# Value products of a cross-attention kernel issued as two matmuls of 256 moving columns in place of one of 512

## The chip, the core and the metric

The kernel runs on one core of a Trainium2 chip. The metric is the device time in microseconds of one execution, taken as the median of several runs. One more execution is taken with the hardware profiler; all rows below come from that one.

## What is computed

The input `x` has 8 batches of 128 tokens of width 512. It goes through a cross attention with 32 heads of width 128 and then through a linear layer whose weights are decoded from 4-bit codes.

```python
def _L0_xattn_ref(hidden_states, key_value_states, attention_mask, position_bias, ln_weight, w_q, w_k, w_v, w_out):
    x = _rmsnorm(hidden_states, ln_weight)
    h_q = (x @ w_q.T).reshape(b, lq, H, DH)
    h_k = (key_value_states @ w_k.T).reshape(b, lk, H, DH)
    h_v = (key_value_states @ w_v.T).reshape(b, lk, H, DH)
    score = jnp.einsum('bqhd,bkhd->bhqk', h_q, h_k)
    score = score + position_bias[None]
    score = softmax over keys, masked
    attn = jnp.einsum('bhqk,bkhd->bqhd', score, h_v).reshape(b, lq, H * DH)
    return hidden_states + attn @ w_out.T

x = x + _L0_xattn_ref(_layernorm(x), ctx_4096, mask, ...)
x = x + _L0_ffn_ref(_layernorm(x), ...)
```

The change concerns `h_v` alone, the values: for each batch the 128 context tokens (width 512) times a slice of `w_v`.

## The kernel before

The 32 heads are worked in 8 groups of 4. Queries, keys, values, the output product and the last linear layer are split products: each fp32 operand is kept as a high part and a low part of type fp32r, and a product is the sum of high x high, high x low and low x high, three matmuls for each 128-wide chunk of the contraction. The width of 512 has four chunks (C = 4), so a projection of 512 columns is 12 matmuls into one PSUM bank. The function `three` (L815 issues its matmuls) does this; a pair's first entry is the stationary operand (128x128, loaded as weights ahead of every matmul), the second the moving one. Scores (L862), attention (L922) and transposes (L868, L875, L903) run on plain fp32 operands.

For the values, `value_pairs(b)` gives the context tokens of batch b (`ctx_hi`, `ctx_lo`) as the stationary operand and the `w_v` slice of a group (`wv_hi`, `wv_lo`, four heads side by side, G * DH = 512 columns) as the moving one. The name in a row of the profile, `proj_ps<-wv_hi,ctx_hi`, has the moving operand first. `values(n, bank, b)` waits until the bank of two products before has been drained, makes the 12 matmuls and counts `proj_done` once. ScalarE (`drain`, L442) copies the bank of 512 columns to `v`.

TensorE's order is written out by hand. Ahead of the loop: a warm-up, the first keys, four LoRA products with 16 rows (L891), the value product of batch 0 (which calls `three` directly, with a wait inside), the values of batches 1 to 3, keys, the values of batches 4 to 7 with transposes of x between them, queries. Beside this GpSimd (L379, L382, L371) forms the residual and the first biases. Then comes a loop of 7 passes over the groups 0 to 6 and, written out apart, the last group. In a pass, for each of four heads: scores, the queries of the next head, attention of the head before (which waits for `pT_loaded`, the DMA that brings the turned probabilities), the keys of the next head. After the second head come 8 output products; after the fourth, 8 value products of the next group alternate with 8 output products of 6 matmuls each. The last group makes no values; it is followed by the last output products and the last linear layer.

Of the kernel before, what the change touches and what calls it, by code (L numbers as in the profile page):

```python
# [10 lines left out]
C = D // P  # L11
H = 32
DH = 128
G = 4
# [57 lines left out]
def xattn_ffn(nc, x_d, ctx_d, mask_d, lnw_d, q_d, k_d, pos_d, wo_d, wv_d, codes_d, absmax_d, wa_d, wb_d, out_d):  # L72
    with ExitStack() as ctx:
# [3 lines left out]
        def sem(name):  # L77
            return ctx.enter_context(nc.semaphore(name))
# [104 lines left out]
        proj_done = sem("proj_done")  # L183
# [623 lines left out]
        def _(pe):  # L807
            def three(out, pairs, sem_done, wait=None):
                n = 3 * len(pairs)
                i = 0  # L810
                for c, ((l_hi, l_lo), (r_hi, r_lo)) in enumerate(pairs):
                    if wait:
                        wait(c)
                    for l, r in ((l_hi, r_hi), (l_hi, r_lo), (l_lo, r_hi)):
                        m = pe.matmul(out, l, r, start=(i == 0), stop=(i == n - 1))  # L815
                        i += 1
                m.then_inc(sem_done, 1)

            def proj_bank(n, bank):
                pe.wait_ge(proj_drained, n - PROJ_BANKS + 1)  # L820
                return proj_ps[bank][:, :]

            def value_pairs(b):
                at = slice(b * L, (b + 1) * L)
                return [((ctx_hi[:, c, at], ctx_lo[:, c, at]), (wv_hi[:, c, :], wv_lo[:, c, :])) for c in range(C)]

            def values(n, bank, b):
                three(proj_bank(n, bank), value_pairs(b), proj_done)

            def project(n, which, hf):  # L830
                a_hi, a_lo = ((xn_hi, xn_lo), (ctx_hi, ctx_lo))[which]
# [57 lines left out]
            for c in range(C):  # L889
                bank = proj_ps[1][:, :] if c == 0 else proj_bank(1 + c, (1 + c) % 2)  # L890
                pe.matmul(bank, wa[:, c * P:(c + 1) * P], wb, start=True, stop=True).then_inc(proj_done, 1)  # L891
            three(proj_bank(1 + C, 1), value_pairs(0), proj_done, wait=lambda c: pe.wait_ge(wv_lo_done, c + 1))
            for b in range(1, HB):
                values(1 + C + b, (1 + b) % 2, b)
# [11 lines left out]
            for b in range(HB, B):  # L906
                values(2 + C + b, b % 2, b)
                if b == B - 2:
                    transpose_x(0)
# [36 lines left out]
            def group(g, last):  # L946
                for j in range(1, G if last else G + 1):
                    h = G * g + j
                    n = PROJ_LOOP + PROJ_GROUP * g + 4 * (j - 1)
                    scores(h, n)  # L950
                    if last and j == G - 1:
                        for b in range(B):
                            if b in TURN_BEFORE:
                                turn(TURN_BEFORE.index(b))
                            output(g, 0, b, wo_hi, wo_lo)
                        pe.wait_ge(pT_loaded, 16 * NQ * NQ * h)
                        attend(g, j - 1, moved)
                        pe.wait_ge(last_pT_done, 2)
                        attend(g, j, lambda b: last_pT[:, b, :])
                        for b in range(B):  # L960
                            if b == FFN_TRANSPOSE_BEFORE:
                                ffn_transpose(0)
                            output(g, j, b, qk_hi, qk_lo)
                        continue
                    queries(n, h + 1)
                    pe.wait_ge(pT_loaded, 16 * NQ * NQ * h)
                    attend(g, j - 1, moved)
                    keys(n, h + 1)
                    if j == G:
                        pe.wait_ge(wv_lo_done, C * (g + 2))  # L970
                    if j % 2 == 0 and not last:
                        for b in range(B):
                            if j == G:
                                values(n + 4 + b, b % 2, b)
                            output(g, j - 2, b, wo_hi, wo_lo)
# [56 lines left out]
```

## Time and profile before

| | us |
|---|---|
| median of 3 runs | 871.59 (871.3 to 871.93) |
| profiled execution | 869.9 |
| its span, first to last instruction | 868.1 |
| TensorE busy in it | 857.5 |
| VectorE, ScalarE, GpSimd busy | 513.0, 340.3, 366.2 |
| mean granted TensorE clock | 0.998 of 2.4 GHz |

The engines work side by side, so their busy times don't add. PE is TensorE's matmuls and PEld its weight loads, which overlap them. A matmul's record is longer than the time it holds TensorE: the next one starts before it ends. So starts are compared with starts.

### The profile page before, as it was taken

Reading aid. Unit: us, or ns where it says so; the run is one execution under the profiler, and the core shown is the slowest. Engines: PE = TensorE matmul, PEld = TensorE weight load, DVE = VectorE, ACT = ScalarE, POOL = GpSimd, SP = SyncE. Lnnn points to the kernel's source line nnn. Section 1 sums busy time; section 2 is a strip of 40 time slices with the busy share of each in tenths; the row PEclk is TensorE's granted clock in tenths of the full one; section 3 lists DMA queues with packets and bytes.
Section 4 is the critical chain, followed back from the end, with each engine's and each line's share of the span. In section 5 each row is a group of like instructions: output and inputs, shape, how many; then the busy total and the mean of one; then the engine's idle time right before and its main releaser. Section 6 shows DMA issues by size and latency. Waiting matters only on the chain.

```text
span 868.1 us, 13682 instructions
## 1 busy us (share of the span) xinstructions
PE 857.5 (99%) x4292; PEld 723.9 (83%) x4292; DVE 513.0 (59%) x781; ACT 340.3 (39%) x939; POOL 366.2 (42%) x341
## 2 busy tenths in 40 slices
PE   9999999999999999999999999999999999999898
PEld 6887888888888888888888888888888888888786
DVE  5658682387615775176823867157751778328683
ACT  5346261253414444153622535135341436225332
POOL 0996272162704345043630627034450436408730
PEclk9999999999999999999999999999999999999999
DMA  8112331032310323013220323103230132202002
GB/s 314 52 42 83 105 102 52 0 107 71 102 34 23 112 68 107 4 50 114 80 71 0 104 74 97 39 19 112 59 112 12 47 104 61 78 0 65 25 13 86
DMA packets 52581, 60.79 MB, mean 70 GB/s; under 512 B 11312, under 2 KB 33456, under 8 KB 52432
## 3 DMA queue, kind: packets, MB, share of 16 engines
q1 hardware_dynamic: 52560, 60.54, 23.5%
q8 instruction: 10, 0.16, 0.1%
q14 instruction: 11, 0.09, 0.0%
HBM read 42.14 MB, written 2.10 MB: 51 GB/s over the span
## 4 chain that ended last, share of the span: by engine, by line
PE 82%; POOL 9%; DVE 3%; SPq 2%; issue 2%; DMA 1%; ACT 1%; POOLq 0%; DVEq 0%
PE proj_ps L815 49%; PE out_ps L815 21%; PE out_ps L922 6%; PE s_ps L862 5%; POOL scratch L379 2%; POOL scratch L402 2%; SPq L271 2%; POOL scratch L405 1%; POOL resid L382 1%; POOL bias L371 1%; DMA v<-ctx_dram 1%; DVE qk_lo L614 1%; DVE p L671 0%; DMA pT<-p_turned 0%; PE proj_ps L875 0%
## 5 line engine op out<-in xcount | busy, mean ns | idle before, releaser
L371 POOL TENSOR_TENSOR bias<-pos_raw,mask_add 128x1024 f32<-128x1024 f32 x32 | 69.0, 2155 | 396.5 <-DVE p L671 395.7
L709 DVE TENSOR_TENSOR resid<-out_ps,resid 128x512 f32<-128x512 f32 x136 | 92.2, 688 | 238.6 <-PE out_ps L815 238.6
L402 POOL TENSOR_SCALAR scratch<-codes 128x256 f32<-128x256 int32 x120 | 157.2, 1310 | 19.8 <-POOL scratch L405 16.3
L505 ACT ACTIVATE p_blocks<-p,neg_max 128x128 f32<-128x128 f32 x248 | 96.1, 389 | 136.0 <-DVE neg_max L673 136.0
L442 ACT ACTIVATE v<-proj_ps 128x512 f32<-128x512 f32 x64 | 38.3, 598 | 196.8 <-PE proj_ps L815 196.8
L614 DVE TENSOR_TENSOR qk_lo<-qk_raw,qk_hi 128x512 fp32r<-128x512 f32 x64 | 100.8, 1576 | 7.6 <-ACT qk_hi L442 7.6
L815 PE MATMUL proj_ps<-ctx_hi,qk_hi 128*128 128x512 f32 x256 | 103.2, 403 | 0.3 <-DVE ctx_lo L614 0.3
L815 PE MATMUL proj_ps<-xn_hi,qk_hi 128*128 128x512 f32 x256 | 102.5, 400 | 0.1
L815 PE MATMUL proj_ps<-wv_hi,ctx_hi 128*128 128x512 f32 x256 | 100.6, 393 | 0.0
L815 PE MATMUL proj_ps<-wv_lo,ctx_hi 128*128 128x512 f32 x256 | 100.2, 392 | 0.0
L815 PE MATMUL proj_ps<-ctx_hi,qk_lo 128*128 128x512 f32 x256 | 100.2, 391 | 0.0
L815 PE MATMUL proj_ps<-wv_hi,ctx_lo 128*128 128x512 f32 x256 | 100.1, 391 | 0.0
L815 PE MATMUL proj_ps<-ctx_lo,qk_hi 128*128 128x512 f32 x256 | 99.9, 390 | 0.0
L815 PE MATMUL proj_ps<-xn_hi,qk_lo 128*128 128x512 f32 x256 | 99.8, 390 | 0.0
L815 PE MATMUL proj_ps<-xn_lo,qk_hi 128*128 128x512 f32 x256 | 99.8, 390 | 0.0
L815 PE MATMUL out_ps<-wo_hi,attn_hi 128*128 128x512 f32 x240 | 93.6, 390 | 0.0
L815 PE MATMUL out_ps<-wo_hi,attn_lo 128*128 128x512 f32 x240 | 93.4, 389 | 0.0
L815 PE MATMUL out_ps<-wo_lo,attn_hi 128*128 128x512 f32 x240 | 93.4, 389 | 0.0
L405 POOL TENSOR_TENSOR scratch<-scratch 128x256 f32<-128x256 f32 x112 | 82.9, 741 | 20.5 <-POOL scratch L402 20.5
L442 ACT ACTIVATE kT<-proj_ps 128x512 f32<-128x512 f32 x64 | 38.3, 598 | 120.1 <-PE proj_ps L815 120.1
L922 PEld LDWEIGHTS out_ps<-pT,v 128*128 128x128 f32 x496 | 59.5, 191 | 7.6 <-issue 3.9
L862 PEld LDWEIGHTS s_ps<-kT,qT 128*128 128x128 f32 x512 | 63.1, 191 | 2.5
(111 smaller groups left out, 1445.1 us busy)
## 6 DMA issues: line engine op xcount, KB each, us to landing
pT<-p_turned SPq DMA_DIRECT2D x496, 32.0 KB, 1.8
qk_raw<-k_dram SPq DMA_DIRECT2D x32, 256.0 KB, 2.8
qk_raw<-q_dram SPq DMA_DIRECT2D x32, 256.0 KB, 2.7
wo_raw<-wo_dram SPq DMA_DIRECT2D x32, 256.0 KB, 2.8
wv_raw<-wv_dram SPq DMA_DIRECT2D x30, 256.0 KB, 3.5
resid<-x_dram SPq DMA_DIRECT2D x2, 1024.0 KB, 10.7
pos_raw<-pos_dram SPq DMA_DIRECT2D x32, 64.0 KB, 2.9
out_dram<-resid SPq DMA_DIRECT2D x8, 256.0 KB, 2.1
```

The source lines that it names most:

```text
L271: sp.dma_start(pT[Q * k:Q * (k + 1), i, :, :], p_turned[Q * i:Q * (i + 1), k, :, :]).then_inc(pT_loaded, 16)
L371: pool.tensor_tensor(bias[:, :, :], pos, mask_add[:, :, :], ALU.add).then_inc(bias_done, 1)
L379: pool.tensor_scalar(scratch[:, :], resid[:, b, :], mean_var[:, b, 0:1], rstd[:, b:b + 1], ALU.subtract, ALU.mult).then_inc(hidden_step, 1)
L402: then(pool.tensor_scalar(level if code == 0 else picked, codes[:, :], float(code), value, match, ALU.mult))
L405: then(pool.tensor_tensor(level, level, picked, ALU.add))
L442: return act.activation(out, in_, ACT.Copy, **kw)
L505: e = act.activation(out(b), p[:, b, :].rearrange("p (k c) -> p k c", c=Q), ACT.Exp, bias=neg_max[:, b:b + 1], accum_out=prob_sum[:, b:b + 1])
L614: return dve.tensor_tensor(out, whole, hi.bitcast(f32), ALU.subtract)
L709: dve.tensor_tensor(resid[:, b, :], out_ps[bank][:, :], resid[:, b, :], ALU.add).then_inc(out_drained, 1)
L815: m = pe.matmul(out, l, r, start=(i == 0), stop=(i == n - 1))
L862: s = pe.matmul(s_ps[hf][:, i, :], qT[:, at], kT[:, at], start=True, stop=True)
L922: o = pe.matmul(bank[:, i * L:(i + 1) * L], v[:, b, j * DH:(j + 1) * DH], by_keys(b), start=True, stop=True)
```

## The change

`values` no longer calls `three`. It makes the product in two halves of 256 columns (two heads each), one after the other, into the two halves of the same PSUM bank. Each half goes through all four chunks and all three part products, so each weight tile is loaded twice, once for each half. The wait ahead and the single count of `proj_done` behind stay as they were. The value product of batch 0, which calls `three` itself, isn't changed.

```diff
             def values(n, bank, b):
-                three(proj_bank(n, bank), value_pairs(b), proj_done)
+
+                ps = proj_bank(n, bank)
+                pairs = value_pairs(b)
+                for i in range(2):
+                    two = slice(i * G * DH // 2, (i + 1) * G * DH // 2)
+                    for c, ((l_hi, l_lo), (r_hi, r_lo)) in enumerate(pairs):
+                        for k, (l, r) in enumerate(((l_hi, r_hi), (l_hi, r_lo), (l_lo, r_hi))):
+                            m = pe.matmul(ps[:, two], l, r[:, two], start=(c == 0 and k == 0),
+                                          stop=(c == C - 1 and k == 2))
+                m.then_inc(proj_done, 1)
```

## Rows read from the trace of the kernel before

**Rows 1.** The page, busy time, share and instructions of each engine.

```profile
PE 857.5 (99%) x4292; PEld 723.9 (83%) x4292; DVE 513.0 (59%) x781; ACT 340.3 (39%) x939; POOL 366.2 (42%) x341
```

**Rows 2.** The page, chain of work that ended last, by line.

```profile
PE proj_ps L815 49%; PE out_ps L815 21%; PE out_ps L922 6%; PE s_ps L862 5%; POOL scratch L379 2%; POOL scratch L402 2%; SPq L271 2%; POOL scratch L405 1%; POOL resid L382 1%; POOL bias L371 1%; DMA v<-ctx_dram 1%; DVE qk_lo L614 1%; DVE p L671 0%; DMA pT<-p_turned 0%; PE proj_ps L875 0%
```

**Rows 3.** Busy time by stretch: stretch, length, engines (x), clock, DMA, GB/s.

```profile
15.00:17.00 2.00, 2.00 (x6) 1.54 (x6) 1.69 (x4) 2.00 (x5) 0.00 (x0) 0.50 1.05 386
...
171.00:272.00 101.00, 101.00 (x510) 85.81 (x509) 58.57 (x88) 38.42 (x110) 39.44 (x36) 1.00 0.23 68
```

**Rows 4.** Waits of TensorE: us in total, times, longest.

```profile
PE out_ps L922 <- DMA pT<-p_turned: 1.6, 3, 0.7
```

**Rows 5.** Groups by line, TensorE: count | busy us, mean ns | idle before.

```profile
L815 PE MATMUL proj_ps<-wv_hi,ctx_hi 128*128 128x512 f32 x256 | 100.6, 393 | 0.0
L862 PE MATMUL s_ps<-kT,qT 128*128 128x128 f32 x512 | 63.3, 277 | 0.0
L875 PE MATMUL proj_ps<-ident,p_blocks 128*128 128x128 f32 x16 | 2.4, 271 | 0.0
```

**Rows 6.** Instructions in order of time, PE, last pass: start us, length us.

```profile
773.09 0.39 PE L815 MATMUL proj_ps<-wv_hi,ctx_hi 128*128 128x512 f32 x1
773.31 0.39 PE L815 MATMUL proj_ps<-wv_lo,ctx_hi 128*128 128x512 f32 x1
773.54 0.39 PE L815 MATMUL proj_ps<-wv_hi,ctx_lo 128*128 128x512 f32 x1
```

**Rows 7.** Chain in order of time, end of the last pass.

```profile
765.09 2.72 PE proj_ps L815 x12
```

**Rows 8.** Instructions in order of time, ScalarE, idle before in brackets.

```profile
767.85 0.60 ACT L442 ACTIVATE v<-proj_ps 128x512 f32<-128x512 f32 x1 [3.48 <-PE proj_ps L815]
```

**Rows 9.** Instructions in order of time, PE, around the rise of the clock.

```profile
14.75 0.63 PE L815 MATMUL proj_ps<-wv_lo,ctx_hi 128*128 128x512 f32 x1
...
17.31 0.54 PE L815 MATMUL proj_ps<-wv_lo,ctx_hi 128*128 128x512 f32 x1
...
18.38 0.40 PE L815 MATMUL proj_ps<-wv_hi,ctx_lo 128*128 128x512 f32 x1
18.62 0.39 PE L815 MATMUL proj_ps<-wv_hi,ctx_hi 128*128 128x512 f32 x1
```

**Rows 10.** A weight load in order of time, last pass.

```profile
773.09 0.19 PEld L815 LDWEIGHTS proj_ps<-wv_lo,ctx_hi 128*128 128x128 f32 x1
```

**Rows 11.** Weight loads in order of time, after a pause.

```profile
839.54 0.19 PEld L815 LDWEIGHTS out_ps<-wv_hi,xn_hi 128*128 128x128 f32 x1 [0.30 <-issue]
839.64 0.19 PEld L815 LDWEIGHTS out_ps<-wv_lo,xn_hi 128*128 128x128 f32 x1
```

**Rows 12.** Instructions in order of time, PE: one head's scores.

```profile
777.17 1.95 PE L862 MATMUL s_ps<-kT,qT 128*128 128x128 f32 x16
```

**Rows 13.** Instructions in order of time, PE: LoRA products, two together and one.

```profile
11.26 1.02 PE L891 MATMUL proj_ps<-p_turned 16*128 16x512 f32 x2
...
13.64 0.59 PE L891 MATMUL proj_ps<-p_turned 16*128 16x512 f32 x1
```

**Rows 14.** Instructions in order of time, PE: four transposes.

```profile
838.88 0.60 PE L875 MATMUL proj_ps<-ident,p_blocks 128*128 128x128 f32 x4
```

**Rows 15.** Chain in order of time, start of the kernel and first pass.

```profile
63.25 2.16 POOL bias L371
65.42 0.70 DVE p L671
...
84.04 1.88 DMA pT<-p_turned
...
126.73 2.05 PE out_ps L922 x16
128.77 8.20 PE proj_ps L815 x36
```

**Rows 16.** The page, the queue of instructions.

```profile
q8 instruction: 10, 0.16, 0.1%
```

## The prediction

> **What bounds the kernel now.** The reader begins with the busy line of the page: TensorE is busy for 857.5 of 868.1 us [rows 1]. A busy TensorE alone proves little, because records of matmuls overlap, so the chain of work that ended last comes second. By line, 49% of the span in that chain are products into `proj_ps` and 21% products into `out_ps`, both issued by `three` (L815) [rows 2]. Third, the table by stretches: a stretch of 101 us, about the length of a pass of the head loop, has TensorE busy for all of it, at a granted clock of 1.00 [rows 3]; the five stretches of that length behind it are the same. Fourth, the waits of TensorE: for the turned probabilities it waits three times, 1.6 us in total [rows 4]. So in the seven passes of the loop whatever TensorE does longer is paid in full, unless it only fills one of those waits. The question is then what a matmul of 256 columns costs beside one of 512.
>
> The duration in a row isn't that cost. A matmul of 512 columns has a mean duration of 393 ns [rows 5], but the next one starts 0.22 to 0.23 us later [rows 6], and twelve of them in the chain take 2.72 us [rows 7], which is 226.7 ns each. I count by these start-to-start distances throughout.
>
> **What is changed, in numbers.** `values` is called for batches 1 to 7 ahead of the loop (7 calls) and for 8 batches at the end of each of the 7 passes (56 calls). The first product of the kernel calls `three` itself and stays. A call has 4 chunks x 3 products = 12 matmuls, each with its own weight load. After the change it has 24 of 256 columns, again each with its own load, since the loop over the two column halves is the outermost and the weights differ from one matmul to the next. In all 63 x 12 = 756 matmuls of 512 become 1512 of 256. Columns, PSUM bank, eviction and the one semaphore count per call are the same. No wait is added, and nothing is moved past another queue. ScalarE's eviction takes 0.60 us after a wait of 3.48 us for TensorE [rows 8], so a later product only makes that wait longer; the same is true of VectorE's adds.
>
> **The price of one split.** One matmul of 512 columns costs 226.7 ns. It becomes two matmuls of 256; the two together are to be compared with 226.7 ns. The break-even point is 113.3 ns for each. No row shows a 256-column matmul of this kind, so I bound it.
>
> What part of the 226.7 ns is columns? Between 15 and 17 us the granted clock is 0.50, the lower level of 1.2 GHz [rows 3], and the starts of the same products run from 14.75 to 17.31 us in six steps [rows 9], 2.56/6 = 426.7 ns each, which is 512 columns at one column per cycle of 1.2 GHz and nothing beside it. At 2.4 GHz the columns are thus worth 213.3 ns and 13.3 ns are left over. Those 13.3 ns are the whole matter:
>
> 1. If they belong to the instruction (its weight switch, or its load running into the reads of the matmul), a matmul of 256 costs 106.7 + 13.3 = 120.0 ns, the pair 240.0, and each split costs +13.3 ns.
> 2. If they go with the columns, the pair costs 226.7 and the split only what is truly fixed.
>
> The weight load must also fit below the shorter matmul. The load of the next matmul starts within 0.01 us of the start of the current one [rows 6, 10], and after a pause the second load starts 0.10 us after the first [rows 11]: a load occupies its path for about 0.10 to 0.11 us, though its record lasts 0.19. Below 227 ns that is well hidden; below 107 to 120 ns it only just is. The nearest rows for such a tight rhythm are the scores: 16 matmuls of 128 columns in full precision, each with a load, run in 1.95 us, the last with a duration of 277 ns [rows 5, 12], so (1.95 - 0.277)/15 = 111.5 ns from start to start. These take two cycles a column (the LoRA products of 512 columns in the same precision show (1.02 - 0.59) = 0.43 us between two starts at the upper clock, that is 1024 cycles [rows 13]), so each is 256 cycles, 106.7 ns, of array time with a load below it: the same as a 256-column matmul of the value products, and 4.8 ns above its array time.
>
> I take 120.0 ns and not 111.5. The leftover of 13.3 ns appears where columns are read at one per cycle, and only there: the LoRA products, 512 columns in 1024 cycles, are within the rounding of a row (0.01 us) of 426.7 ns, and the transposes of 128 columns take (0.60 - 0.271)/3 = 109.7 ns, 3 over the 106.7 of 256 cycles [rows 5, 13, 14]. It is absent at the lower clock, when reads come half as fast. What would explain this is a next load that disturbs the full-rate reads of the running matmul, once per load; and each of the new matmuls has such a load under it from start to end. The upper end for one matmul that behaves like this comes from the widest distance that repeats today, 0.24 us just after the clock has risen [rows 9]; rounded, that is at least 235 ns, 21.7 over the columns, so 128.4 ns for one of 256. The lower end is the 111.5 ns of the scores.
>
> **The sum.** The 56 calls in the loop have 672 matmuls: 672 x 13.3 ns = 8.96 us, all on TensorE's path.
>
> The 7 calls ahead of the loop have 84 matmuls: 84 x 13.3 ns = 1.1 us. I take them at nothing. The chain of that stretch runs through GpSimd's residual work and its second bias, which ends at 65.4 us, then through VectorE and the DMA of the turned probabilities [rows 15], and TensorE stands waiting for that DMA three times, 1.6 us in total and up to 0.7 [rows 4]. The last of these is at 126.7 us; the first value product of the loop comes just behind, in the stretch from 128.8 us [rows 15]. So the cover is 1.6 us, and the loop's products have none of it. If the cover is gone, this part costs 1.1 us.
>
> The profiled execution took 869.9 us with a span of 868.1, and would take 869.9 + 9.0 = 878.9. The median of the runs is 871.6, 1.7 us above the profiled one, so the prediction for the median is 871.6 + 9.0 = 880.6 us.
>
> The Trainium skill (TensorE: Matmul & The Clock Gate, "Back-to-back issue gap") puts the fixed part of a warm matmul at about 2.5 ns, and says under "Part 2: What happens when you issue a matmul" that the next weights are read through a port of their own and take nothing from the running matmul. By it a split would cost 2.5 ns, 672 x 2.5 = 1.7 us in all, 873.3 us as an estimate. It would also make 215.8 ns of today's 226.7, so the trace doesn't bear it out for these operands.
>
> **Rivals.**
>
> - *Most of the leftover goes with the columns.* For it: the fixed part that the transposes show is only some 3 ns, with the rounding 1 to 5 [rows 5, 14]. Against it: no extra at the lower clock, and no extra in the LoRA products, which read as many columns. Then the cost is 672 x 3 ns = 2.0 us, 873.6, and between 0.7 and 3.4 us by the rounding; with no fixed part at all, 871.6. This is also the case in which the Trainium skill's small fixed part, from the section above, would hold. Chance 0.22, of which 0.16 within 0.2%.
> - *The pair runs at the rhythm of the scores, and the kernel gets faster.* The price is 2 x 111.5 = 223 ns, 3.7 less than today: 672 x -3.7 = -2.5 us, 869.1 us. It decides at every value product of the loop from the moment a 256-column matmul starts less than 113.3 ns after the one before. For it: 16 matmuls in a row do so with the same cycles and the same load. Against it: they read at half the rate. Chance 0.10, of which 0.09 below -0.2%.
> - *Weights and moving columns share one rate.* Today (512 + 128) columns are read in 226.7 ns, 2.82 per ns. Then one of 256 costs 384/2.82 = 136 ns, the pair 272, +45.3 ns: 672 x 45.3 = 30.5 us, and the products ahead of the loop 3.8 less the cover of 1.6, so about 904 us. Against it: 213.3 of the 226.7 ns are explained by the columns alone. Chance 0.12.
> - *The shorter form runs at another rate, or the longer loop has to be loaded again.* At the two cycles a column of the scores the pair costs 4 x 111.5 = 446 ns, +219: 672 x 0.219 = 147 us, over 1010 us. The instructions of the loop grow by 8 x 24 on TensorE; today only 10 pieces of instructions come on queue 8 in the whole run [rows 16]. Chance of both 0.06.
>
> **How the numbers follow.** The forecast (a fixed cost of about 13 ns for each matmul, 880.6 us) has 0.50. Its own upper end is 128.4 ns for one matmul: 672 x (256.8 - 226.7) ns = 20.2 us, and 84 x 30.1 = 2.5 less the cover of 1.6 ahead of the loop, which makes 892.7; its lower end is where the first rival begins. With the first two rivals that is 0.82; the second sets the low end, 869.0 (a little below its 869.1). The high end is 892.7. The other two, 0.18, are left out. A measurement of this kernel tells about 0.2% (1.7 us) from no change. Faster by more: 0.09. Within: 0.16 + 0.01 = 0.17. Slower by more: 0.50 + 0.06 + 0.12 + 0.06 = 0.74.
>
> **What the profile of the changed kernel would show.** Twelve pairs of a value product would take 24 x 0.120 = 2.88 us in the chain in place of 2.72, with starts 0.12 us apart; 0.111 to 0.113 would speak for no loss, 0.136 for a shared rate, 0.22 for another rate. A pass of the loop would be 96 x 13.3 ns = 1.28 us longer and TensorE busy in all of it. Ahead of the loop TensorE's waits for the turned probabilities should shrink by up to 1.1 us, and the start of the first pass should hardly move. The forecast is wrong if the starts are 120 ns apart and the passes don't grow, or if the weight loads start later than the matmuls before them.

## The result and the profile after

| | before | after |
|---|---|---|
| median of 4 runs, us | 871.44 (870.87 to 871.93) | 881.29 (880.76 to 882.78) |
| ratio of the runs, 95% interval | | 1.0116 (1.0098 to 1.0134) |
| profiled execution, us | 869.9 | 881.7 |
| its span, us | 868.1 | 879.9 |

The kernel is 9.85 us slower by the medians. The interval of the ratio is +8.5 to +11.7 us.

The page of the changed kernel, its busy line, the chain by line and one of the three groups of the split products (L835 is the new matmul):

```profile
PE 869.6 (99%) x5048; PEld 763.3 (87%) x5048; DVE 514.0 (58%) x781; ACT 340.6 (39%) x939; POOL 364.7 (41%) x341
...
PE proj_ps L815 35%; PE out_ps L815 21%; PE proj_ps L835 21%; PE out_ps L931 6%; PE s_ps L871 5%; POOL scratch L402 2%; SPq L271 2%; POOL scratch L405 1%; DMA v<-ctx_dram 1%; PE proj_ps L900 1%; POOL bias L371 1%; DMA pT<-p_turned 0%; PE out_ps L912 0%; PE proj_ps L884 0%; DVE p L671 0%
...
L835 PE MATMUL proj_ps<-wv_hi,ctx_lo 128*128 128x256 f32 x504 | 142.6, 283 | 0.0
```

TensorE's count has gone from 4292 matmuls [rows 1] to 5048, 756 more, and its busy time is 12.1 us longer. The other engines have the instructions they had, and VectorE and ScalarE their time within 1 us. The mean duration of a value matmul went from 393 [rows 5] to 283 ns, which says little: by durations two halves would cost 566 ns for 393.

The starts say it. Instructions in order of time on PE, last pass of the changed kernel; start and length in us, to be held against [rows 6]:

```profile
754.83 0.28 PE L835 MATMUL proj_ps<-wv_hi,ctx_hi 128*128 128x256 f32 x1
754.94 0.28 PE L835 MATMUL proj_ps<-wv_lo,ctx_hi 128*128 128x256 f32 x1
755.06 0.28 PE L835 MATMUL proj_ps<-wv_hi,ctx_lo 128*128 128x256 f32 x1
755.18 0.28 PE L835 MATMUL proj_ps<-wv_hi,ctx_hi 128*128 128x256 f32 x1
...
757.58 0.28 PE L835 MATMUL proj_ps<-wv_hi,ctx_lo 128*128 128x256 f32 x1
757.70 0.40 PE L815 MATMUL out_ps<-wo_hi,attn_hi 128*128 128x512 f32 x1
757.94 0.40 PE L815 MATMUL out_ps<-wo_lo,attn_hi 128*128 128x512 f32 x1
758.17 0.39 PE L815 MATMUL out_ps<-wo_hi,attn_lo 128*128 128x512 f32 x1
```

From 755.06 to 757.70 there are 22 steps: 2.64/22 = 120.0 ns, the price that the prediction took. Two things were not in its sum. The step behind the first half-width matmul is only 0.11 to 0.12 us. And the output matmuls that follow, which nobody has changed, start 0.24 and 0.23 us apart at first. The chain in order of time has both in two pieces:

```profile
754.99 2.87 PE proj_ps L835 x24
757.87 1.39 PE out_ps L815 x6
```

A value product takes 2.87 us in place of 2.72 [rows 7], the six output matmuls behind it 1.39 in place of 6 x 226.7 ns = 1.36. Together that is 0.18 us, 8 times a pass. The chain over the whole span, the 48 output matmuls of one place in each of the seven passes, shows what a pass costs; before:

```profile
93.58 10.88 PE out_ps L815 x48
195.98 10.88 PE out_ps L815 x48
297.71 10.88 PE out_ps L815 x48
...
704.74 10.88 PE out_ps L815 x48
```

and after:

```profile
95.88 10.88 PE out_ps L815 x48
199.05 10.88 PE out_ps L815 x48
302.19 10.88 PE out_ps L815 x48
...
715.01 10.88 PE out_ps L815 x48
```

From the second to the seventh pass it is 704.74 - 195.98 = 508.76 us before and 515.96 after: 7.20 us in five passes, 1.44 us each, and 10.1 us in seven. From the first to the second it is only 0.77 us more (102.40 and 103.17). The other 0.67 us were cover inside the first pass: before, TensorE waited there 0.44 us for the turned probabilities, and the attention matmuls behind the wait took 2.05 us [rows 15]. In the changed kernel that wait is gone, and they take 0.23 us less:

```profile
128.59 1.82 PE out_ps L931 x16
```

And the first place itself comes 2.30 us later (93.58 and 95.88).

Of those 2.30 us the change can have made 1.1 at most. Ahead of the loop the two profiled executions differ in something else too. The stretch from 13 to 27 us, before and then after (length, busy times, granted clock in the third place from the end):

```profile
13.00:27.00 14.00, 14.00 (x52) 10.83 (x52) 11.99 (x27) 6.45 (x14) 4.33 (x9) 0.88 0.87 298
```

```profile
13.00:27.00 14.00, 14.00 (x73) 11.34 (x73) 11.22 (x25) 6.62 (x13) 3.57 (x9) 0.76 0.89 304
```

The execution before spent a longer part of this stretch at the upper level: 0.12 x 14 us = 1.7 us of clock are missing in the one after. The two terms add up to 2.8 us, more than the 2.30, so the share of each stays open. That TensorE could pass them on is seen in the chain. Before, it ran through GpSimd there [rows 2, 15]; in the changed kernel, in this execution, it runs through TensorE, by way of the split products themselves:

```profile
20.23 8.63 PE proj_ps L835 x72
31.61 8.63 PE proj_ps L835 x72
```

Such a start probably makes most of the difference between the profiled executions (11.8 us apart) and the medians (9.85); two other executions, below, have a clock of 1.00 there, and their chain runs through GpSimd. TensorE's waits in the changed kernel:

```profile
PE out_ps L931 <- DMA pT<-p_turned: 1.0, 2, 0.9
```

Three waits of 1.6 us in total [rows 4] have become two of 1.0 in total.

### The profile page after: what moved, and what is told of

It is laid out like the page before. It is cut to its first block, busy times and chain, and to the rows that moved or that the text cites. A ratio compares the mean times of both kernels' runs of the same rounds, so it can differ in the third digit from the quotient of the medians.

```text
span 879.9 us, 15194 instructions
## 1 busy us (share of the span) xinstructions
PE 869.6 (99%) x5048; PEld 763.3 (87%) x5048; DVE 514.0 (58%) x781; ACT 340.6 (39%) x939; POOL 364.7 (41%) x341
## 4 chain that ended last, share of the span: by engine, by line
PE 89%; POOL 4%; SPq 2%; DVE 1%; issue 1%; DMA 1%; ACT 0%; POOLq 0%; DVEq 0%
PE proj_ps L815 35%; PE out_ps L815 21%; PE proj_ps L835 21%; PE out_ps L931 6%; PE s_ps L871 5%; POOL scratch L402 2%; SPq L271 2%; POOL scratch L405 1%; DMA v<-ctx_dram 1%; PE proj_ps L900 1%; POOL bias L371 1%; DMA pT<-p_turned 0%; PE out_ps L912 0%; PE proj_ps L884 0%; DVE p L671 0%
## 5 line engine op out<-in xcount | busy, mean ns | idle before, releaser
L835 PE MATMUL proj_ps<-wv_hi,ctx_lo 128*128 128x256 f32 x504 | 142.6, 283 | 0.0
L835 PE MATMUL proj_ps<-wv_lo,ctx_hi 128*128 128x256 f32 x504 | 142.6, 283 | 0.0
L835 PE MATMUL proj_ps<-wv_hi,ctx_hi 128*128 128x256 f32 x504 | 142.4, 283 | 0.0
L835 PEld LDWEIGHTS proj_ps<-wv_hi,ctx_hi 128*128 128x128 f32 x504 | 96.5, 191 | 2.5
L835 PEld LDWEIGHTS proj_ps<-wv_lo,ctx_hi 128*128 128x128 f32 x504 | 96.5, 191 | 2.3
L835 PEld LDWEIGHTS proj_ps<-wv_hi,ctx_lo 128*128 128x128 f32 x504 | 96.5, 191 | 0.0
```

Of the source, the lines that this page charges most:

```text
L835: m = pe.matmul(ps[:, two], l, r[:, two], start=(c == 0 and k == 0), stop=(c == C - 1 and k == 2))
```

## The experiments

All are edits of `values` in the kernel before, unless said otherwise. Ratios are against the kernel before on the same chip.

**Where the cost arises: in the loop or ahead of it.** Two kernels; in each, one of the two places calls the split form and the other the whole one (`values_whole` is the old `values`).

```diff
 # loop_only: ahead of the loop
-                values(1 + C + b, (1 + b) % 2, b)
+                values_whole(1 + C + b, (1 + b) % 2, b)
...
-                values(2 + C + b, b % 2, b)
+                values_whole(2 + C + b, b % 2, b)
 # start_only: in the loop
-                                values(n + 4 + b, b % 2, b)
+                                values_whole(n + 4 + b, b % 2, b)
```

> The 56 value products in the loop are split into halves of 256 columns, the 7 ahead of the loop stay whole. If a split costs a fixed 13.3 ns and nothing else, this kernel is 672 x 13.3 = 9.0 us above the kernel before; with what the trace of the changed kernel shows beside it (one product with its output product takes 4.26 us in place of 4.08, 56 times) it is 10.1 us above it. If the products ahead of the loop had a real share of the measured 9.85 us, at most 8.8 us would be left here.

> Only the 7 value products ahead of the loop are split. My theory, that the chain of GpSimd and the DMA of the turned probabilities covers them: no change (within 0.5 us). Rival, that TensorE's order is the bound there too: 84 x 13.3 ns = 1.1 us slower. In the trace the wait for the turned probabilities at 70.5 us should shrink by about 1.1 us under the theory.

`loop_only`: 881.69 us, ratio 1.0121 (1.0107 to 1.0136), +10.5 us and at least 9.3. Its passes are 103.2 us long, as in the changed kernel. `start_only`: 871.67 against 871.23, ratio 1.0006 (0.9995 to 1.0017), -0.4 to +1.5 us. So the whole of the measured loss is found in the loop. Whether the seven products ahead of it cost nothing or their full 1.1 us can't be told: the interval holds both. The expected sign, a shorter wait at 70.5 us, did not show either. The waits of TensorE in `start_only`:

```profile
PE out_ps L933 <- DMA pT<-p_turned: 2.4, 2, 1.9
```

The first of the two is 0.5 us, as the one before the change; the second, 1.9 us, is at 87 us. Three lines of the chain of `start_only`, and the stretch from 86 to 92 us:

```profile
63.40 2.14 POOL bias L371
...
87.36 3.32 PE out_ps L933 x16
90.69 5.82 PE proj_ps L815 x24
```

```profile
86.00:92.00 6.00, 4.63 (x21) 4.36 (x22) 5.49 (x9) 1.84 (x4) 5.06 (x6) 0.72 0.71 198
```

Up to GpSimd's second bias the chain is that of the kernel before, 0.15 us later (63.40 and 63.25 [rows 15]), with all seven products split. So in this execution they were covered up to there, at a clock of 1.00 from 13 to 27 us. At 87 us something else came in: the DMA was late, TensorE waited 1.9 us for it, and the granted clock in the stretch around the wait is 0.72, so that the attention matmuls took 3.32 us in place of 2.05. The prediction's ground for this term thus holds in `start_only` and not in the changed kernel's profiled execution, and one execution of each can't say which of the two is usual.

**Is it the length of the weight load?** The prediction explained the 13.3 ns by a next load that runs into the reads of the current matmul. Shorter loads should then cost less. `narrow` keeps 512 moving columns and loads 64 weight columns in 8 of 12 matmuls; `narrow256` does the same in halves. Both leave out part of the values of half the tokens. A matmul with fewer weight columns also writes fewer rows of its PSUM bank, so these runs change two things at once.

```diff
+                        rows = L if c in (0, C - 1) and k in (0, 2) else L // 2
+                        m = pe.matmul(ps[0:rows, :], l[:, 0:rows], r, start=(c == 0 and k == 0),
+                                      stop=(c == C - 1 and k == 2))
```

> All value products of values() stay at 512 moving columns, but 8 of the 12 matmuls load only 64 weight columns (the second half of the tokens gets only four of the twelve part products, so this part of the computation is left out). If the 13.3 ns above the column time come from the weight load that runs below the matmul, each of the 8 shorter loads takes half of it: starts 220 ns apart in place of 226.7, 56 x 8 x 6.7 ns = 3.0 us faster. If they belong to the matmul instruction as such, or to its 512 columns, starts stay at 226.7 and the time at 871.4.

> As the changed kernel, with halves of 256 columns, but 16 of the 24 matmuls load only 64 weight columns (the second half of the tokens gets only a third of its part products). Load running into the reads: starts 106.7 + 6.7 = 113.3 ns apart above the shorter loads, 56 x 16 x 6.7 = 6.0 us below the changed kernel, about 875.3. A fixed cost of the instruction: 120 ns stay, 881.3. A load path that is full at 120 ns (the load itself as the bound): the distance falls to the array time, 107 to 109 ns, about 870 to 871.5.

The chain of `narrow`, last pass:

```profile
747.26 2.76 PE proj_ps L832 x12
750.02 1.36 PE out_ps L815 x6
```

2.76/12 = 230 ns, not less than 226.7 but more; the time is 872.82 us, ratio 1.0024 (1.0014 to 1.0035). With loads of half the length the 512-column matmuls are slightly slower. In `narrow256` the same piece of the chain is

```profile
750.30 2.78 PE proj_ps L834 x24
```

which is 115.8 ns on average, 876.43 us, ratio 1.0058 (1.0043 to 1.0072). The 113.3 ns were expected above the 16 shorter loads and 120 above the 8 full ones, (16 x 113.3 + 8 x 120)/24 = 115.6 on average, so the mean is the expected one. Single distances don't follow the loads as well. Four rows of one product of `narrow256`:

```profile
754.66 0.28 PE L834 MATMUL proj_ps<-wv_hi,ctx_hi 128*64 128x256 f32 x1
755.23 0.28 PE L834 MATMUL proj_ps<-wv_hi,ctx_lo 128*64 128x256 f32 x1
...
756.04 0.28 PE L834 MATMUL proj_ps<-wv_hi,ctx_hi 128*64 128x256 f32 x1
756.63 0.28 PE L834 MATMUL proj_ps<-wv_hi,ctx_lo 128*64 128x256 f32 x1
```

Each pair is five steps apart, all above short loads: 0.57 us or 114 ns each in the first half of the product, 0.59 us or 118 ns each in the second. The agreement of the mean may thus be chance. The first explanation fell for 512 columns and stood, by its mean, for 256. From this I formed another: the extra goes with the columns (17 cycles for 16 columns, 113.3 ns for 256), and the 120.0 ns are the path of the full load at its limit. It would have meant that the predicted number was right by accident. The next four runs test it.

**Columns or a fixed part?** `w32_256` and `w32_512` load 32 weight columns in every matmul of `values` and leave out the values of three quarters of the tokens; `s384_128` and `s320_192` have full loads and cut the 512 columns unevenly.

```diff
 # s384_128; s320_192 has ((0, 320), (320, 512))
+                for lo_, hi_ in ((0, 384), (384, 512)):
+                    two = slice(lo_, hi_)
 # w32_256; w32_512 has ((0, 512),)
+                for lo_, hi_ in ((0, 256), (256, 512)):
+                    two = slice(lo_, hi_)
...
+                            m = pe.matmul(ps[0:32, two], l[:, 0:32], r[:, two], start=(c == 0 and k == 0),
+                                          stop=(c == C - 1 and k == 2))
```

> Two halves of 256 columns as in the changed kernel, but every matmul of values() loads only 32 weight columns (three quarters of the tokens get no values). New theory, after the shorter loads left 512 columns at 227 ns and took 256 columns from 120 to 115: the 13.3 ns go with the columns (16 columns take 17 cycles), and the 120 ns of the full 256-column matmul are the weight load's path filled up. Then starts are 113.3 ns apart here and the kernel is within 0.3% of the kernel before. Old theory, a fixed 13.3 ns for each matmul: 120 ns, 880 us.

> 512 columns as in the kernel before, 32 weight columns for each matmul of values() (three quarters of the tokens get no values). New theory (the extra goes with the columns): 226.7 ns between starts, 871.4 us. If even a small load costs by its length: 213.3 + 3.3 = 217 ns, 672 x 10 = 6.7 us faster.

> Value products in a part of 384 and one of 128 columns. New theory: 384 x 17/16 / 2.4 = 170 ns above a hidden load; 128 columns would be 56.7 ns, but the load path holds them at 108 to 120. A pair 278 to 290, 672 x 51 to 63 ns = 34 to 42 us slower, 906 to 914. Old theory (fixed 13.3 ns and no bound by the load): 173.3 + 66.7 = 240, as the halves, 881 us. If a short moving operand runs in more cycles a column: 213 ns or more for the 128, 940 us or more.

> Value products in a part of 320 and one of 192 columns. New theory: 320 columns take 320 x 17/16 / 2.4 = 141.7 ns, 192 (85 ns of columns) are held at 112 to 120 by the load. Old theory: 146.7 ns for the 320 and 93.3 for the 192. Total by the new one 672 x (254 to 262 - 226.7) = 18 to 24 us slower, 890 to 895; by the old one 881.

The chain of `w32_256` and then of `w32_512`, last pass:

```profile
752.18 2.83 PE proj_ps L833 x24
```

```profile
749.96 2.78 PE proj_ps L833 x12
```

With a load of a quarter of the length, 256 columns take 2.83/24 = 117.9 ns and 512 columns 2.78/12 = 231.7. The new explanation asked for 113.3 and 226.7. The times are 878.66 us, ratio 1.0084 (1.0061 to 1.0107), and 876.84, ratio 1.0065 (1.0046 to 1.0084), where it had forecast next to no change. The new explanation fell here, and the first one again: a load of a quarter should have left 110 ns and 217. `s320_192` speaks against the new one too. Instructions in order of time on PE:

```profile
767.83 0.31 PE L833 MATMUL proj_ps<-wv_lo,ctx_hi 128*128 128x320 f32 x1
...
769.30 0.31 PE L833 MATMUL proj_ps<-wv_hi,ctx_lo 128*128 128x320 f32 x1
...
769.76 0.27 PE L833 MATMUL proj_ps<-wv_hi,ctx_hi 128*128 128x192 f32 x1
...
770.65 0.27 PE L833 MATMUL proj_ps<-wv_hi,ctx_lo 128*128 128x192 f32 x1
```

Ten steps of 320 columns take 1.47 us, 147 ns each: 133.3 ns of columns and 13.7 more, not the 141.7 of 17 cycles for 16 columns. Eight steps of 192 columns take 0.89 us, 111 ns each, where the columns and 13.3 would be 93.3. `s384_128` shows the same with its own lengths:

```profile
794.45 0.34 PE L834 MATMUL proj_ps<-wv_hi,ctx_hi 128*128 128x384 f32 x1
...
795.52 0.33 PE L834 MATMUL proj_ps<-wv_hi,ctx_hi 128*128 128x384 f32 x1
795.69 0.34 PE L834 MATMUL proj_ps<-wv_lo,ctx_hi 128*128 128x384 f32 x1
...
796.56 0.22 PE L834 MATMUL proj_ps<-wv_hi,ctx_hi 128*128 128x128 f32 x1
...
796.84 0.28 PE L834 MATMUL proj_ps<-wv_hi,ctx_hi 128*128 128x128 f32 x1
...
797.74 0.28 PE L834 MATMUL proj_ps<-wv_hi,ctx_lo 128*128 128x128 f32 x1
```

The last five steps of 384 columns take 0.87 us, 174 ns each (160 + 14), and eight of 128 take 0.90, 112 to 113 each. The first six steps of 384 columns are wider, 1.07 us or 178 ns each, so the 174 are those of a stream that has settled. So at 256, 320, 384 and 512 columns a full-width fp32r matmul costs, in a settled stream, its columns and a fixed part of 13 to 14 ns; at 192 and 128 the distance stays at 111 to 113 ns. That is the distance of the scores too [rows 5, 12]. The totals: `s320_192` 895.82 us, ratio 1.0280 (1.0249 to 1.0310), just above the 890 to 895 expected; `s384_128` 921.64, ratio 1.0576 (1.0544 to 1.0608), nearly 8 us above the upper end of what was expected. Its passes are 107.8 us long, 6.0 more than before: 42 us in the loop, the upper end. The rest lies ahead of the loop, where 84 splits at 57 ns are 4.8 us and where TensorE still waits 2.8 us for the DMA; that part wasn't taken further.

**Is it the change to other weights?** `same_weights` puts the two halves that use the same weights next to each other, for ten of the twelve matmuls.

```diff
+                        first, last = (c == 0 and k == 0), (c == C - 1 and k == 2)
+                        for two in (slice(0, 512),) if first or last else (slice(0, 256), slice(256, 512)):
+                            m = pe.matmul(ps[:, two], l, r[:, two], start=first, stop=last)
```

> Ten of the twelve matmuls of a value product are split into halves of 256 columns that follow each other directly, so that the same weights are loaded twice in a row; the first and the last stay at 512. Theory: every matmul costs its columns at 2.4 GHz and 13.3 ns, whatever weights it has: 120 ns for each half, 56 x 10 x 13.3 = 7.5 us slower than before, about 879 (with the slower start of the products behind it up to 880). Rival: the 13.3 ns are the change to other weights, and a half with the weights of the one before costs 107 to 109 ns: 56 x 10 x (-11) + 7.5 = 1.3 us slower at most.

```profile
751.35 2.85 PE proj_ps L833 x22
```

2 x 226.7 + 20 x 120 ns = 2.853 us, which is the piece of the chain. 878.41 us, ratio 1.0084 (1.0064 to 1.0105), +7.2 us. Loading weights that are already there costs as much as loading others, so the order of the halves is no way out.

**Is it the kind of operand?** The value products read constant bf16 tiles of the same shapes, always the same two, so the values aren't computed.

```diff
+                for i in range(3 * C):
+                    m = pe.matmul(ps, bf_w[:, :], bf_m[:, :], start=(i == 0), stop=(i == 3 * C - 1))
```

> The 12 matmuls of each value product in values() read constant bf16 operands of the same shape (128 weight columns, 512 moving columns) in place of the fp32r ones, so the values aren't computed. If the 13.3 ns belong to 4-byte operands, starts are about 216 ns apart and the kernel is 672 x 10.9 = 7.3 us faster than before, 864. If they belong to any matmul with a load, 226.7 ns and 871.4.

> The same constant bf16 operands in halves of 256 columns. If the 13.3 ns belong to 4-byte operands: about 109 ns a half, a pair 218, 672 x (218 - 226.7) = 5.6 us faster than the kernel before, 866, and the split itself costs about 672 x 2.5 = 1.7 us against the run with 512 columns. If they belong to any matmul: 120 ns, 881.

The chain of `bf16_512`, and its value product beside its output product:

```profile
741.13 2.61 PE proj_ps L834 x12
743.74 1.40 PE out_ps L819 x6
...
769.96 1.73 PE proj_ps L834 x8
```

1.73/8 = 216 ns, and 2.61/12 = 217 over a whole product: 3 to 4 ns above the columns in place of 13. For `bf16_256` the timeline merges 24 matmuls into one row, and the group gives the mean duration of one:

```profile
741.97 2.79 PE L836 MATMUL proj_ps<-bf_m,bf_w 128*128 128x256 bf16 x24
```

```profile
L836 PE MATMUL proj_ps<-bf_m,bf_w 128*128 128x256 bf16 x1512 | 175.3, 273 | 0.0
```

(2.79 - 0.273)/23 = 109.4 ns, again 3 above the columns. The times are 865.67 us, ratio 0.9938 (0.9918 to 0.9958), and 867.35, ratio 0.9965 (0.9950 to 0.9980). The gain is smaller than the 7.3 and 5.6 us expected, partly because the output product behind takes 1.38 to 1.40 us here as well. Splitting costs 1.7 us by the medians with these operands, no more than the noise, and 9.85 with fp32r. The small fixed part that the Trainium skill gives (TensorE: Matmul & The Clock Gate, "Back-to-back issue gap", about 2.5 ns) agrees with these two runs; the fp32r runs show 13.3. The pair changes more than the type, though: its data are constant and its tiles don't change from one matmul to the next. That repeated weights alone don't remove the 13.3 ns is shown by `same_weights`; constant data with fp32r weren't tried.

**Does the price hold elsewhere?** `split_qk` leaves the values whole and splits the query and key products instead, 127 products.

```diff
             def project(n, which, hf):
...
-                three(proj_bank(n, hf),
...
+                for i in range(2):
+                    two = slice(i * D // 2, (i + 1) * D // 2)
...
+                            m = pe.matmul(ps[:, two], l, r[:, two], start=(c == 0 and k == 0),
+                                          stop=(c == C - 1 and k == 2))
```

> Query and key products in halves of 256 columns, value products whole. 127 products of 12 matmuls are split. By the price found (24 matmuls of a product take 2.87 us in place of 2.72, the first one after a 512 being 7 ns shorter): 127 x 0.153 = 19.4 us slower, about 891; the first passes can hide 1 to 2 us of it in their waits for the turned probabilities, 889 to 891. If the price were special to the value products with their output products in between, another sum would come out.

886.28 us, ratio 1.0174 (1.0156 to 1.0192), +15.1 us, and less than the 17.6 at the low end of what was expected. Chain of `split_qk`, then of the kernel before, two products each:

```profile
691.71 5.75 PE proj_ps L841 x48
```

```profile
691.99 5.47 PE proj_ps L815 x24
```

48 halves take 5.75 us, 119.8 ns each, so the price of a half holds. What I had wrong is what they replace: after scores or attention the whole products take 5.47 to 5.49 us and not 24 x 226.7 ns = 5.44. The difference is 0.27 us for two products, 4 heads x 2 x 0.27 = 2.2 us a pass, 15 us in seven passes. The last group adds 3 x 2 x 0.27 = 1.6 us, of which TensorE's wait for VectorE (1.1 us before, 0.6 now) takes up a part. That makes some 16 us, within the interval of +13.6 to +16.7.

## Why the prediction came out right, point by point

- *TensorE's order is the bound in the loop.* Right: seven times the loss of a pass is 10.1 us and the kernel lost 9.85 by the medians, and behind the first pass TensorE waits in the loop neither before nor after.
- *The price of a half, 120.0 ns.* Right: 120.0 measured. Its form holds too, columns at 2.4 GHz and a fixed 13.3 ns, which the prediction had from one length at two clock levels: 320 and, once settled, 384 columns lie on it at 147 and 174.
- *Its explanation, a next load that disturbs the reads once per load.* Not borne out. The extra is 9 ns at 256 columns and 17 at 512 when two thirds of the loads are halved, and 11 and 18 when all are a quarter: it is not in proportion to the load, and at 512 columns it grows. So the price was right although the reason given for it was not, and that reason was part of the choice of 120.0 over 111.5. What stands is that the part is fixed per matmul, that it was there with the fp32r operands and not with the constant bf16 ones, and that it is no smaller for repeated weights. What in the hardware makes it is open. So is whether the 4-byte moving reads or the 4-byte load bring it: the bf16 runs changed both, and the data.
- *Most of the leftover goes with the columns.* Out: it wanted about 115 ns or less for 256 columns, and 120.0 were measured.
- *The scores' rhythm as the lower end.* The rival that gave a faster kernel (111.5 ns a half) was wrong for 256 columns but names a real bound: it is, within 2 ns, the distance at which 192 and 128 columns end up.
- *The sum.* 8.96 us predicted for the loop, 10.1 measured. The missing term is the work behind the split product: the output matmuls, 0.03 us slower for each of 56, +1.5 us, less 7 ns for each first half, -0.4.
- *The products ahead of the loop at nothing.* Open: -0.4 to +1.5 us measured, so 0 and 1.1 are both possible. Its ground, that the chain there runs through GpSimd, held in `start_only` and failed in the profiled execution of the changed kernel, where the chain ran through TensorE at a granted clock of 0.76. The prediction's sign, that the start of the first pass would hardly move, failed there too (the first output products start at 95.9 us in place of 93.6); how much of this is the split and how much the lower clock is open. Executions at one clock don't agree either: at 0.88 from 13 to 27 us, as in the kernel before, these products start at 93.5 us in `same_weights` (0.9 us of split work ahead of the loop) and at 95.3 in `narrow256` (0.4 us). Cover there was: the third wait and the slower start behind it, 0.67 us inside the first pass and ahead of its value products, are gone in the changed kernel.
- *A shared rate, or another rate for the shorter form.* Both out: 120.0 ns against 136 and 223. Nor is the loop loaded anew in each pass; queue 8 has 11 pieces in the whole run in place of 10 [rows 16].

The total is 0.7 us from the predicted one, with a loop that costs 1.1 us more than its sum and a median that can be told to about 1.7 us; the closeness itself proves nothing beyond that.

## What to carry to other kernels

A matmul in a dense stream costs more than its columns, and the fixed part differs with the operands: here 13.3 ns with fp32r and 3 with constant bf16. It can be read from a trace without any experiment, as the start-to-start distance less the columns at the granted clock, and it is what each split costs, as long as a half stays above the least distance (111 to 113 ns here with fp32r, reached at 192 columns). That the 128-column weight load sets this least distance is likely, since scores with such loads keep it too; no run has shorter loads below so few columns. Count also what comes behind: the next matmuls, though unchanged, can start a few nanoseconds further apart for a while.

## What I had not expected of the hardware

- 512-column fp32r matmuls with fewer weight columns, and so fewer output rows, were slower: 226.7 ns with 128 weight columns in each, 230 with 64 in most, 231.7 with 32 in all.
- 226.7 and 120.0 ns are very steady once a stream runs, but the first few 512-column matmuls behind a stretch of a shorter rhythm start 0.23 to 0.24 us apart. Behind bf16 products the six output matmuls take 1.38 to 1.40 us in place of 1.36 as well, and in `s384_128` the first six matmuls of 384 columns were 178 ns apart and the last five 174.
- How long TensorE ran at the lower clock level ahead of the loop differed between executions: the granted clock from 13 to 27 us was 0.88 in the kernel before, 0.76 in the changed one and 1.00 in `start_only`, whose start is that of the changed kernel.
